# One adaLN block with attention and a top-2 expert FFN: another order of work inside the attention loop

## What was changed

The work is the same, instruction for instruction in kind and number, but for what follows.

- On PE: tile 0 is turned at step 10 and tile 1 at step 0 of the next iteration (was 8 and 9). `values` stands at steps 2 and 8 (was 1 and 7), `project` at 3 (was 2), `project_values` at 5 (was 3), `out_rows` at 7 (was 5), the transposes of `o_n` at 10 (was 8), the output projection at step 1 of the next iteration (was 10), the transposes of `xn` at step 3 of the next iteration (was 8), the gate logits at 5 (was 10), the ranks at 10 (was 1). `values` gets a list of chunks, which in both calls is all of them.
- The transposes of `xn` go to `tail_bank` (was `chain_a`).
- On ACT the copy of tile 1 moves to step 1 of the next iteration, that of tile 0 stays in step 10, `we_hi` goes from 11 to 2, the others follow their inputs.
- On DVE `place` stands at steps 10 and 11 (was 2 to 7), `scale_norm` at step 0 and `gate_out` at step 1 of the next iteration, `route` at 6 to 8.
- On POOL the residual sum comes near the start of the iteration, `rstd0` before the rope sums, and the four sends of a sequence are one iteration later, spread out. This adds a stage `sending` (i-4), and the pipeline has one more iteration at its end.
- The units of `BY_QUERY` come in another order: the short ones of both pairs first. The row maxima of pair 0 are complete at step 7 (was 5), of pair 1 at 11.

The diff, cut to its core ("..." also stands for removed lines of the ACT and PE parts, which the listing above shows):

```diff
-BY_QUERY = [(p, c, js) for p in range(PAIRS)
-            for c, js in ((0, (0, 1, 2, 3)), (1, (0, 1, 2, 3)), (2, (0, 1)), (2, (2, 3)), (3, (0, 1)), (3, (2, 3)))]
+BY_QUERY = [(0, 0, (0, 1, 2, 3)), (0, 1, (0, 1, 2, 3)), (1, 0, (0, 1, 2, 3)), (1, 1, (0, 1, 2, 3)),
+            (0, 2, (0, 1)), (0, 2, (2, 3)), (0, 3, (0, 1)), (0, 3, (2, 3)), (1, 2, (0, 1)), (1, 2, (2, 3)), (1, 3, (0, 1)), (1, 3, (2, 3))]
+LAST_QUERY = (7, 11)
...
-            for i in range(-3, B + 3):
-                iteration(i, *(0 <= i + n < B for n in (-3, -2, -1, 0, 1, 2, 3)))
+            for i in range(-3, B + 4):
+                iteration(i, *(0 <= i + n < B for n in (-4, -3, -2, -1, 0, 1, 2, 3)))
...
+                bn, b0, b1, bb, bs, bz = i + 3, i + 2, i + 1, i - 2, i - 3, i - 4
+                if sending:
+                    send_rows(bz, 0)
+                if routing:
+                    pool.wait_ge(gated_ready, bb + 1)
+                    xs = x_sb[:, NS * bb:NS * bb + NS, :]
+                    nc.gpsimd.tensor_tensor(xs, xs, gated[:], ALU.add).then_inc(pool3a.sem, 1)
...
+                if placing:
+
+                    pool.wait_ge(act_xn.sem, act_xn.after(bs, "xn_hi"))
+                    words = send[:, bs % 2, 0, :, 0:D].bitcast(F16)
+                    nc.gpsimd.tensor_tensor(words[:, :, D:2 * D], xn[:], words[:, :, 0:D], ALU.subtract).then_inc(low_xn, 1)
...
-                    send_rows(bs, 0)
-                    send_rows(bs, 1)
-                    send_rows(bs, 2)
...
+                    if closing:
+                        if k == 4:
+                            act.wait_ge(probs_used, HG * 2 * (ba + 1))
+                            nc.scalar.activation(o_t[:, ba % 2], o_bank[:].rearrange("p (g t) -> p g t", t=S), ACT.Copy).then_inc(group_saved, 1)
+                        if k == 11:
+                            act.wait_ge(pe3a.sem, pe3a.after(ba, "on_t"))
+                            nc.scalar.activation(on_sb[:], tail_bank[:, 0:S], ACT.Copy).then_inc(act3a.sem, 1)
+                    if placing:
+                        if k == 3:
+                            act.wait_ge(pe3b.sem, pe3b.after(bs, "xn_t"))
+                            nc.scalar.activation(xn_t[:], tail_bank[:, 0:S], ACT.Copy).then_inc(act_xn.sem, 1)
...
+                            nc.scalar.activation(send[:, bs % 2, 0, :, 0:D].bitcast(F16)[:, :, 0:D], xn[:], ACT.Copy).then_inc(act_xn.sem, 1)
+                        if k == 7:
+                            act.wait_ge(low_xn, bs + 1)
+                            nc.scalar.activation(send[:, bs % 2, 1, :, 0:D].bitcast(F16), send[:, bs % 2, 0, :, 0:D].bitcast(F16), ACT.Copy).then_inc(act_place.sem, 1)
                         if k == 9:
...
+                            act.wait_ge(vec3c.sem, vec3c.after(bs, "gap"))
...
+                    if routing and k == 9:
+                        act.wait_ge(pool3b.sem, pool3b.after(bb, "shifted"))
...
+                    if s1 and k == 1:
+                        act.wait_ge(later_turned, b1 + 1)
+                        if due(b1 - 2):
+                            act.wait_ge(cols_ready, NK * (b1 - 2))
+                        nc.scalar.activation(qk_t[:, b1 % 3, :, P:], chain_b16.rearrange("p (j t) -> p j t", t=P), ACT.Copy).then_inc(later_saved, 1)
                     if s0:
                         if k == 0:
                             act.wait_ge(pe0.sem, pe0.after(b0, "x_t"))
                             nc.scalar.activation(ht32[:], chain_a[:, 0:S], ACT.Identity, scale=scale_in[:, b0:b0 + 1], bias=shift_in[:, b0:b0 + 1]).then_inc(act0.sem, 1)
...
+                        if k == 2:
+                            act.wait_ge(wstage_in[b0 % 2], 48 * (b0 // 2 + 1))
+                            nc.scalar.activation(we_hi[:, :, CHUNK * b0:CHUNK * b0 + CHUNK], wstage[:, b0 % 2], ACT.Copy).then_inc(act0.sem, 1)
+                        if k == 5:
                             act.wait_ge(v_ready, 2 * (b0 + 1))
...
@@ -636,17 +660,12 @@
                             act.wait_ge(pool0.sem, pool0.after(b0, f"turn{t}"))
...
+                        if k == 10:
+                            act.wait_ge(pe0.sem, pe0.after(b0, "t0"))
                             if due(b0 - 2):
                                 act.wait_ge(cols_ready, NK * (b0 - 2))
...
+                            nc.scalar.activation(qk_t[:, b0 % 3, :, 0:P], chain_b16.rearrange("p (j t) -> p j t", t=P), ACT.Copy).then_inc(act0.sem, 1)
...
-                if k == 2:
+                if k == 10:
...
-                        if k in (5, 11):
-                            turn_max(b1, k // 6)
-                    if s0:
-                        if k in (3, 4):
-                            turn(b0, (3, 4).index(k))
-                        if k in (6, 7):
-                            high_queries(b0, (6, 7).index(k))
-                    if closing:
-                        if k == 6:
-                            divide(ba)
-                        if k == 10:
-                            gate_out(ba)
+                        if k in LAST_QUERY:
+                            turn_max(b1, LAST_QUERY.index(k))
                     if norm:
-                        if k == 4:
+                        if k == 2:
                             if bn == 0:
                                 vec.wait_ge(x_in0, 16)
                             if bn == 2:
                                 vec.wait_ge(x_in1, 16)
                             statistics(bn, vecn, st0)
-                        if k == 5:
+                        if k == 3:
                             moments(bn, vecn, st0, mv0)
-                        if k == 6:
                             variance(bn, vecn, mv0, ve0)
-                        if k == 10:
+                        if k == 9:
                             normed(bn, vecn, pooln, mv0, rstd0, xhat0)
                     if routing:
-                        if k == 0:
+                        if k == 1:
+                            gate_out(bb)
+                        if k == 3:
                             vec.wait_ge(pool3a.sem, pool3a.after(bb, "resid"))
                             statistics(bb, vec3b, st3)
-                        if k == 1:
+                        if k == 4:
                             moments(bb, vec3b, st3, mv3)
                             variance(bb, vec3b, mv3, ve3)
-                        if k == 3:
+                        if k == 6:
                             normed(bb, vec3b, pool3b, mv3, rstd3, xhat3)
-                        if k == 6:
+                        if k == 10:
                             mean_square(bb)
-                        if k == 8:
-                            scale_norm(bb)
-                        if k == 11:
-                            route(bb, 0)
+                    if s0:
+                        if k in (4, 5):
+                            turn(b0, (4, 5).index(k))
+                        if k in (6, 7):
+                            high_queries(b0, (6, 7).index(k))
+                    if closing and k == 8:
+                        divide(ba)
                     if placing:
-                        if k < 2:
-                            route(bs, k + 1)
+                        if k == 0:
+                            scale_norm(bs)
+                        if k in (6, 7, 8):
+                            route(bs, k - 6)
                         place(bs, k)
...
-                if u == 2:
-                    pe.wait_ge(act0.sem, act0.after(b, "ev1"))
+                if u == 4:
+                    pe.wait_ge(later_saved, b + 1)
...
+                    if s0 and k == 0:
+                        pe.wait_ge(vecn.sem, vecn.after(b0, "xhat1"))
+                        if due(b0):
+                            pe.wait_ge(act0.sem, act0.after(b0 - 1, "h32"))
+                        if 0 <= bs - 1 < B:
+                            pe.wait_ge(vec_place.sem, vec_place.after(bs - 1, "filled"))
+                        for s in range(NS):
+                            t = nc.tensor.transpose(chain_a[:, P * s:P * s + P], xhat0[:, s], ident32[:])
+                        t.then_inc(pe0.sem, 1)
+                    if s1 and k == 0:
+                        pe.wait_ge(vec0.sem, vec0.after(b1, "hi1"))
+                        pe.wait_ge(pool0.sem, pool0.after(b1, "klo1"))
+                        pe.wait_ge(act0.sem, act0.after(b1, "ev0"))
+                        turn_tile(b1, 1).then_inc(later_turned, 1)
+                    if routing and k == 1:
+                        pe.wait_ge(act3a.sem, act3a.after(bb, "on_sb"))
+                        for s in range(NS):
+                            at = slice(P * s, P * s + P)
+                            t = mm(tail_bank[:, at], on_sb[:, at], w_t[:, 3], start=(s == 0), stop=True, skip_group_check=True)
+                        t.then_inc(pe_wo, 1)
+                    if closing and k == 2:
+                        values(ba, 1, range(NC))
+                    if s0 and k == 3:
```

(41 more changed lines are left out.)

203 lines of the change are left out of this document (58 added, 145 removed).

## What the kernel has to compute

```python
h = _layernorm(x) * (1 + ca) + sa
Q, K, V = proj(W_Q), proj(W_K), proj(W_V)            # 16 heads of 8
Q, K = _apply_rope(Q, cos, sin), _apply_rope(K, cos, sin)
scores = einsum('bhsd,bhtd->bhst', Q, K) / sqrt(8)   # causal mask
out = einsum('bhst,bhtd->bhsd', softmax(scores), V)
x = x + ga * (out @ W_O.T)
h = _layernorm(x) * (1 + cb) + sb
xn = h * rsqrt(mean(h * h) + eps) * ln_w
vals, idx = top_k(xn @ Wg + bg, 2);  w = softmax(vals)
x = x + gb * sum_e w_e * ((silu(xn @ W1a_e + b1a_e) * (xn @ W1b_e + b1b_e)) @ W2_e + b2_e)
```

## Where the time went without the edit

| | us |
|---|---|
| median of 3 runs | 680.25 (677.81 to 685.49) |
| the profiled execution | 690.3 |
| its span, first to last instruction | 688.5 |
| mean granted TensorE clock, share of full speed | 0.772 |

### Its profile

The page is one execution under the profiler, slowest core; times in us unless marked ns, Lnnn a source line. Parts: engine busy times, 40 slices in busy tenths (PEclk is TensorE's granted clock), DMA queues, the critical chain, the costliest instruction groups (busy, mean ns, idle before and its releaser), DMA issues.

```text
span 688.5 us, 19984 instructions
## 1 busy us (share of the span) xinstructions
PE 552.5 (80%) x6425; PEld 400.9 (58%) x6426; DVE 425.2 (62%) x1378; ACT 375.7 (55%) x916; POOL 325.8 (47%) x469
## 2 busy tenths in 40 slices
PE   4899879779789879889798799416999999999700
PEld 2455556556556556556565555305888888888600
DVE  5553657556666666665665554563777777777646
ACT  3344546455455555554545535314888888888700
POOL 3421333653553654653653634660454545545553
PEclk9556887676777786676777756656999999999955
DMA  8101010111011011111011110232121221121066
GB/s 241 35 24 29 29 41 26 32 52 29 32 50 31 32 45 37 33 47 33 32 42 39 32 30 25 90 90 60 41 63 50 59 56 54 51 53 54 26 175 191
DMA packets 46920, 37.74 MB, mean 55 GB/s; under 512 B 9234, under 2 KB 41573, under 8 KB 46848
## 3 DMA queue, kind: packets, MB, share of 16 engines
q1 hardware_dynamic: 36288, 25.05, 13.2%
q0 software_dynamic: 4544, 8.54, 3.9%
q10 hardware_dynamic: 6016, 3.21, 1.6%
HBM read 24.77 MB, written 12.78 MB: 55 GB/s over the span
## 4 chain that ended last, share of the span: by engine, by line
PE 62%; DVE 15%; issue 8%; ACT 7%; DMA 3%; POOL 2%; SPq 1%; ACTq 1%; DVEq 1%; POOLq 0%
PE bank L1106 9%; PE bank L1147 8%; PE bank L1126 6%; PE bank L1113 5%; PE bank L1292 3%; DVE nmax L778 3%; PE bank L1294 3%; PE bank L1293 3%; PE bank L1074 3%; PE bank L1089 3%; PE bank L1138 3%; PE bank L1313 2%; ACT qk_t L645 2%; PE bank L1314 2%; PE bank L1315 2%
## 5 line engine op out<-in xcount | busy, mean ns | idle before, releaser
L778 DVE TENSOR_REDUCE nmax<-bank 128x4 f16<-128x256 f32 (+2 forms) x192 | 116.2, 606 | 152.0 <-PE bank L1113 150.3
L595 ACT ACTIVATE probs<-bank 128x512 f32<-128x512 f32 (+1 forms) x192 | 101.0, 526 | 178.2 <-PE bank L1138 176.5
L547 POOL DMA_INDIRECT expert_outs<-probs,number_of x78 | 78.6, 1008 | 95.4 <-ACT probs L678 80.7
L1008 DVE SCALAR_TENSOR_TENSOR probs<-bank,b_sb,probs 128x256 f32<-128x256 f32 x156 | 71.8, 481 | 52.2 <-ACT probs L689 51.5
L1106 PE MATMUL bank<-qk_t 24*64 24x64 f16 (+3 forms) x1024 | 90.0, 287 | 1.6 <-DVE nmax L778 0.6
L1292 PE MATMUL bank<-xt,we_hi 128*128 128x256 f16 x312 | 86.3, 277 | 2.9 <-DVE probs L1008 1.0
L1126 PE MATMUL bank<-qk_t 32*64 32x256 f16 (+3 forms) x1024 | 85.6, 276 | 0.9 <-ACT probs L595 0.9
L1293 PE MATMUL bank<-xt,we_hi 128*128 128x256 f16 x312 | 86.1, 276 | 0.0
L1294 PE MATMUL bank<-xt,we_lo 128*128 128x256 f16 x312 | 86.1, 276 | 0.0
L669 ACT ACTIVATE hh<-probs 128x256 f16<-128x256 f32 x156 | 64.1, 411 | 20.4 <-DVE probs L1008 18.2
L469 POOL DMA_INDIRECT expert_rows<-send,pos_i x64 | 63.7, 995 | 17.2 <-issue 15.1
(11 more groups left out here) (156 smaller groups left out, 1143.9 us busy)
## 6 DMA issues: line engine op xcount, KB each, us to landing
g_in<-expert_rows SPq DMA_DIRECT2D x39, 132.0 KB
qk_t<-nmax_t SPq DMA_DIRECT2D x256, 0.5 KB
mod_b<-mod_rows SPq DMA_DIRECT2D x16, 256.0 KB, 3.2
we_lo<-expert_outs SPq DMA_DIRECT2D x16, 256.0 KB, 4.2
wstage<-in_L_ffn_W1a_dram SPq DMA_DIRECT2D x16, 128.0 KB, 2.3
wstage<-in_L_ffn_W1b_dram SPq DMA_DIRECT2D x16, 128.0 KB, 2.5
wstage<-in_L_ffn_W_dram SPq DMA_DIRECT2D x16, 128.0 KB, 2.3
out_dram<-we_lo ACTq DMA_DIRECT2D x16, 128.0 KB, 3.8
```

Source lines behind the costliest of these rows:

```text
L547: pool.indirect_dma_start(out=outs, out_offset=bass.IndirectOffsetOnAxis(ap=number_of[:, r, s:s + 1], axis=0), in_=y_sb[:, r, s, :], in_of ...
L595: nc.scalar.activation(probs[:, k // 3, first:end], col_bank[k % 2][:, 0:end - first], ACT.Exp, scale=SM_SCALE).then_inc(probs_ready, 1)
L778: nc.vector.tensor_reduce(nmax[:, pair, js[0]:js[-1] + 1, 3 * DK + c], scores, AX.X, ALU.max, negate=True).then_inc(max_ready, 1)
L1008: nc.vector.scalar_tensor_tensor(out=h32[:, f], in0=banks[f][:, TS:2 * TS], scalar=b1_sb[:, 1, bass.ds(e * FB + f, 1)], in1=silu_a[:, f], ...
```

## Timing with the edit

Run time went down by 7.5%.

The change takes the median from 682.87 to 631.79 us (4 runs each, 627.27 to 634.22 for the new one); the ratio is 0.925, 95% interval 0.916 to 0.934. The profiled execution took 634.22 us with a span of 632.4. The forecast was 623, with 597 to 662 around it.

What follows compares the result with a forecast made beforehand. PE was taken as the bound, its 13 attention iterations of 25.65 us lengthened by waits and a half-low clock. Saving 52.7 us there, 3 at the ends and 1 in the drain, total 57, turns 680.25 into 623 us; range 597 to 662.

Steps and rivals of the forecast that it cites:

- The turned tiles: PE's wait for the first turned tile's copy, 2.2 us an iteration, goes: 29.0 us over 13 iterations.
- the four waits: PE's loop waits for the first tile's copy, `v_aug`, POOL's low parts and `xn` all go: 3.5 us an iteration.
- w = 1.8: PE's idle time per attention iteration after the change, 0.4 + 0.5 + 0.6 + 0.2 + 0.1 us; 3.6 before.
- (a) to (d): New waits: maxima behind `place` 0.5 us, ranks behind `member` 0.6, `normed` behind POOL 0.2, sends 0.
- (d): The moved sends on POOL, and SP's queue getting pair 0's maxima two steps later, add 0 us.
- s = 0.35: Share of an attention iteration that PE spends at the low clock after the change; 0.5 before.
- 16.55 us at the high clock: PE's work in one attention iteration, all at the high clock: 9.25 high plus 12.8 low times 0.57.
- T = 21.6: Attention iteration after the change, in us: 18.35 / (1 - 0.15), down from 25.65.
- The ends, 3 us and the drain, 1: Outside the loop: 3 us saved in the fill and last partial iterations, 1 us in the drain.
- The clock does not profit: Rival: the loop's low-clock share stays 0.5 with waits of 2.0 us; 650 us, chance 0.26.
- DVE becomes the bound: Rival: low-clock share falls to 0.1 and DVE limits the iteration to about 19.5 us; 597 us, chance 0.18.
- The lock-up of the iteration's end: Rival: `member`, ranks and `filled` wait round three in-order queues, PE idle 5 us an iteration; 703 us, chance 0.09.

Runs made afterwards that it cites:

- e3: Kernel before, with only the second tile turned at step 0 of the next iteration and copied at ACT's step 1: 636.21 us, ratio 0.925 to before.
- e4: Kernel before, order kept, with 12 unread matmuls of 384 columns where PE waits ahead of the second turned tile: 652.04 us, ratio 0.942 to before.
- e1: Changed kernel, with SP issuing the three loads of the staged expert weights one iteration earlier: 610.41 us, ratio 0.890 to the kernel before.
- e2: Changed kernel, with the copy `we_hi` on ACT moved back from step 2 to step 11: 604.35 us, ratio 0.873 to the kernel before.
- e8: Kernel before, with the second tile turned at step 0 of the next iteration and the new order of query units: 631.50 us, ratio 0.916 to before.
- e9: Changed kernel with `we_hi` at step 11, plus nine unread matmuls an iteration in front of three remaining PE waits: 573.04 us, ratio 0.836 to the kernel before.
- e12: e9 with the old order of the query units (all of pair 0, then all of pair 1): 600.90 us, ratio 0.878 to the kernel before.
- e5: Changed kernel, with the second tile turned one step behind the first again, at step 11: 629.40 us, no interval; ratio of medians to before 0.913.
- e6: Changed kernel, with the old order of the query units (all of pair 0, then all of pair 1): 635.31 us, ratio 0.926 to the kernel before.

## Afterwards

### Why the prediction held, point by point

The time came out 9 us above the forecast, in the range; of the 57 us that were forecast as the gain, the profiled execution shows 56.1. That is luck in good part, since not all steps were right and the errors cancel.

- *The turned tiles are the main wait, and their gap costs clock*: shown. e3 removes it alone and has the whole gain; e4 keeps it and fills it, and gets 0.942.
- *Each of the four waits goes*: all gone. *Rest at step 0, 0.4 us*: 4.7 / 13 = 0.36. *Maxima behind `place`, 0.5*: 3.3 / 13 = 0.25. *The ranks, 0.6*: 1.7 / 13 = 0.13. *w = 1.8*: these and the small wait for a DMA make 11.3 / 13 = 0.87 us, half of what I took. The 0.2 for `normed` behind POOL did not come.
- *The step that failed*: in the sum "What is added", (a) to (d), the move of `we_hi` from step 11 to step 2 has no term. Under (d) SP's queue was looked at for the maxima of pair 0 alone and put at 0; the loads of the weights stand in it behind the eight DMAs of the other half. The missing term is 19.4 / 13 = 1.5 us of PE's idle time an iteration and, by e1 and e2, 2.1 us with the clock. w came to 2.30 instead of 1.8: half of the forecast waits, and this one.
- *The clock, s = 0.35*: the mean clock of 0.78 is s = 0.44, and without the missed wait (e2: 0.85) it is 0.30. Without the missing term it would have been near.
- *The work, 16.55 us at the high clock*: before and e3 have the same work in nearly the same order, so the time busy at the high clock and at the low one must weigh up to the same: 9.36 + 12.69 r = 12.50 + 7.32 r (windows of 0.2 us, 13 iterations) gives r = 0.585 and 16.8 us, near to what was taken. (That the formula gave 25.67 for before was no test of it: it was built from that iteration.) By the same r the change comes to 10.03 + 9.36 r = 15.5 us, 1.3 less (the change and e2, set equal in the same way, give r = 0.62, and the difference would be 1.4). Some 0.7 to 0.8 of it are the four steps that now interleave: e8 has 16.0 to e3's 16.8, and the timelines of e9 and e12 show 0.7. That was not seen; where the other 0.5 come from stays open.
- So T = 21.6 against 21.68 is luck: more idle time (2.30 for 1.8) at a lower clock (0.78 for 0.82) on the one side, less work (15.5 for 16.55) on the other. They cancel: (15.5 + 2.30) / (1 - 0.415 x 0.44) = 21.8.
- *The ends, 3 us and the drain, 1*: the two last iterations gave 5.7, the first `o_t` came 1.8 late, and the drain grew by 1.1. The residual sum is not ahead of the sends there: two of them precede it still.
- *The rivals.* "The clock does not profit": it did, though only to 0.78, and by e4 the clock alone can give 5.8%. Yet the Trainium skill's rule beside it ("TensorE: Matmul & The Clock Gate", section "A second HAM failure mode: psum-queue depth-cycling": short, frequent idling also makes the clock swing) agrees with e2 and e9: e2 has no wait over 1.7 us, most under 0.7, and is low for 5.8 us of 19.5; with three of its waits filled, it is never low. "DVE becomes the bound": no; in the change DVE is busy 15.0 of 21.68 us, and even at e9's 17.34 it is busy 14.7 and PE 16.9. "The lock-up of the iteration's end" did not come: the ranks wait 0.13 us.

What stays open. Whether the tiles' distance still matters once the weights' wait is mended was not tried (e5 was made on the change as it is). That e5 and e6 cost nothing because the weights' wait, set by SP, takes up what they lose, is argued from e6's rows and from e12, where without that wait the same edit costs 1.6 us an iteration; it isn't shown for e5. Some of e3's gain over the 2.2 us wait is clock, and how much of it each gap carries was not separated; nor was it for the three places that e9 fills.

### What to carry to other kernels

Where an order of work is changed, follow every moved instruction back to the queue that issues its input: a copy nine steps earlier is only good if its load is nine steps earlier too, and a load behind a DMA that waits for the end of the iteration is not. A TensorE gap of 2 us was paid for twice here, as a wait and as the slow stretch behind it, so try filling it before rebuilding the order. And where two independent loops issue small matmuls by turns, let neighbours lie in different rows of the array.

### What was unexpected of the hardware

- Useless matmuls paid: 9 of 384 columns an iteration, 1.9 us of PE's busy time, took the loop's clock from 0.85 to 1.00 and the spacing from 19.51 to 17.34 us, and 6 did nearly the same (0.99, 17.48).
- Small fp16 matmuls of 24 or 32 rows in different parts of the array ran side by side when they were neighbours in the queue: 0.35 us for the 12 of step 7, where the same 12 of one pair take 0.56. The order in which two independent loops take their halves decides it.
- Eight DMAs of 0.5 KB took SP 4.36 us to issue in the rows above and up to 4.70 elsewhere in the loop, some 0.55 us each, and what is queued behind them is late by that much.
